# Reciprocal square roots of the recurrent stage: a GpSimd power in place of VectorE's Newton iterations

**Profiler page.** The page is one execution under the profiler, slowest core; times in us unless marked ns, Lnnn a source line. Parts: engine busy times, 40 slices in busy tenths (PEclk is TensorE's granted clock), DMA queues, the critical chain, the costliest instruction groups (busy, mean ns, idle before and its releaser), DMA issues. The chain is left out here.

```text
span 4745.6 us, 47591 instructions
## 1 busy us (share of the span) xinstructions
PE 3907.0 (82%) x16000; PEld 1862.3 (39%) x16000; DVE 2988.1 (63%) x4588; ACT 1521.5 (32%) x3119; POOL 1496.8 (32%) x1119
## 2 busy tenths in 40 slices
PE   6877878588787969878787976669999998998999
PEld 3443435333333333333333333224544543543453
DVE  4756757549997878888797888606603811840660
ACT  5665748311211211111111211015504612631550
POOL 1010110138666656565656665411002002001100
PEclk9988989889898979989898977789999999999999
DMA  5040313110011110101111110132112112211211
GB/s 133 14 82 28 69 38 58 73 45 18 27 45 54 53 62 20 62 26 44 45 45 53 37 53 18 45 140 77 44 65 82 51 58 81 64 55 64 75 45 64
DMA packets 115500, 262.06 MB, mean 55 GB/s; under 512 B 20512, under 2 KB 74656, under 8 KB 97696
## 3 DMA queue, kind: packets, MB, share of 16 engines
q1 hardware_dynamic: 113648, 254.24, 17.4%
q10 hardware_dynamic: 1584, 4.47, 0.3%
HBM read 215.12 MB, written 43.52 MB: 55 GB/s over the span
## 5 line engine op out<-in xcount | busy, mean ns | idle before, releaser
L1320 POOL TENSOR_TENSOR rw_S<-rw_S,rw_recept 128x512 f32<-128x512 f32 x512 | 727.3, 1428 | 601.4 <-DVE rw_S L1053 541.8
L1053 DVE TENSOR_TENSOR_SCAN rw_S<-rw_decay,rw_s,rw_kv 128x512 f32<-128x512 f32 x512 | 818.2, 1616 | 9.0
L977 PE MATMUL psum<-rw_xf,rw_w 128*128 128x512 f32 x1280 | 600.6, 619 | 11.1 <-DVE rw_xf L1163 6.4
L1815 POOL TENSOR_TENSOR l_part<-l_part,l_parts 128x512 f32<-128x512 f32 x48 | 55.4, 1154 | 1141.8 <-ACT l_parts L1767 1141.8
L435 ACT ACTIVATE l_p<-l_nz,l_nmax 128x512 f32<-128x512 f32 x512 | 365.7, 717 | 58.0 <-DVE l_nmax L371 56.7
L1784 ACT ACTIVATE l_p<-l_nz,l_nmax 128x1024 f32<-128x1024 f32 x256 | 294.7, 1151 | 247.6 <-DVE l_nmax L1707 245.8
L977 PEld LDWEIGHTS psum<-rw_xf,rw_w 128*128 128x128 f32 x1280 | 246.2, 198 | 324.1 <-issue 310.5
L277 PE MATMUL psum<-ident,l_p 128*128 128x128 f32 x2048 | 324.6, 283 | 48.0 <-ACT l_pT L427 44.2
L371 DVE CUSTOM_DVE_ANT_0 l_nz<-psum,l_mask 128x512 f32<-128x512 f32 x512 | 332.2, 685 | 41.8 <-PE psum L287 27.5
L901 PE MATMUL psum<-rw_value_parts,rw_pick 32*128 32x512 f32 x1024 | 216.7, 507 | 150.7 <-DVE rw_kv L1047 91.3
L1047 DVE TENSOR_TENSOR rw_kv<-psum,rw_key 128x1024 f32<-128x1024 f32 x256 | 312.5, 1221 | 31.0 <-PE psum L901 21.6
(11 more groups left out here) (205 smaller groups left out, 6277.5 us busy)
## 6 DMA issues: line engine op xcount, KB each, us to landing
rw_w<-in_rw_w SPq DMA_DIRECT2D x64, 1024.0 KB, 4.8
l_stack<-k_parts SPq DMA_DIRECT2D x384, 64.0 KB, 1.9
l_stack<-in_l_m SPq DMA_DIRECT2D x32, 512.0 KB, 3.5
k_parts<-l_parts SPq DMA_DIRECT2D x36, 384.0 KB, 2.5
q_parts<-l_parts SPq DMA_DIRECT2D x32, 384.0 KB, 4.1
l_qs<-q_parts SPq DMA_DIRECT2D x96, 128.0 KB, 4.4
l_stack<-q_parts SPq DMA_DIRECT2D x384, 32.0 KB, 1.8
rw_xf<-x_scratch SPq DMA_DIRECT2D x8, 1024.0 KB, 6.9
```

Of the source, the lines that this page charges most:

```text
L977: mm = pe_.matmul(ps, weight[:, k, m * P:(m + 1) * P], x[:, k, :], start=k == 0, stop=k == CT - 1)
L1053: dve_.tensor_tensor_scan(S[:, T % SLOTS, 1:L + 1], side["decay"][:, g, :], kvb[:, T % 2, :], s0[:, item % B, g, j:j + 1], ALU.mult, ALU.a ...
L1320: pool_.tensor_tensor(S[:, T % SLOTS, 0:L], S[:, T % SLOTS, 0:L], sides[item % 2]["recept"][:, g, :], ALU.mult).then_inc(sem["rS_ready"], 1)
```

**Old kernel.**

| | before |
|---|---|
| time, median of 3 runs | 4743.32 us (4741.09 to 4743.92) |
| profiled execution: time, span | 4747.23 us, 4745.6 us |
| mean granted TensorE clock | 0.899 |
| VectorE busy, whole span | 2988.1 us (63%) |
| TensorE busy, whole span | 3907.0 us (82%) |
| GpSimd busy, whole span | 1496.8 us (32%) |
| ScalarE busy, whole span | 1521.5 us (32%) |

**Task.**

```python
def _ln(x, w, b):
    m = jnp.mean(x, axis=-1, keepdims=True)
    v = jnp.mean((x - m) ** 2, axis=-1, keepdims=True)
    return (x - m) * jax.lax.rsqrt(v + EPS) * w + b        # EPS = 1e-5

xa = _ln(x, ln1_w, ln1_b)            # front norm; then token shift, mixing, r, k, v, g, decay w
...
def step(s, inp):
    k_l, v_l, w_l, r_l = inp
    a = k_l[..., :, None] * v_l[..., None, :]
    out = jnp.einsum('bhs,bhst->bht', r_l, faaaa * a + s)
    s_new = a + w_l[..., None] * s
    return (s_new, out)
_, outs = jax.lax.scan(step, s0, seq)
y = outs.transpose(1, 0, 2, 3)       # 4 x 512 tokens x 32 heads x 16
gm = jnp.mean(y, axis=-1, keepdims=True)
gv = jnp.mean((y - gm) ** 2, axis=-1, keepdims=True)
y = ((y - gm) * jax.lax.rsqrt(gv + EPS)).reshape(B, L, C) * gn_w + gn_b   # group norm
x = x + y * g @ Wo.T
xc = _ln(x, ln2_w, ln2_b)            # back norm; then the channel mixing
...
```

**Modification.** For every reciprocal square root in the recurrent stage, ScalarE now writes variance plus epsilon to SBUF (from PSUM for the group norm), GpSimd raises it to the power of a tile filled with -0.5, and the consumer waits for GpSimd. VectorE keeps the statistics and the scaling. The group norm's power stands one step ahead of where its last Newton iterations stood, and the four steps behind it come one event earlier. The front and back norms use the same kind of chain, at the place of the second of their three steps. Semaphores are added for the new hand-overs.

```diff
--- before.py
+++ after.py
@@ -482,8 +482,8 @@
 COSTS = {"split": 0.0, "stats": 0.0, "rsqrt": 0.0, "turn": 0.6, "ffn_mix": 0.0, "xx": 0.0, "lora": 3.4, "rank": 3.4, "decay": 0.9,
          "mix": 0.9, "gemm": 3.4}
 GROUP_STEPS = 10
-TAKE_Y, COEF, ADD_Y, CENTRE, VAR, NEWTON, TURN_R, SPREAD_R, SCALE_Y, GATE_Y = range(GROUP_STEPS)
-GROUP_AT = (1, 5, 5, 8, 10, 11, 14, 15, 16, 16)
+TAKE_Y, COEF, ADD_Y, CENTRE, VAR, RSTD, TURN_R, SPREAD_R, SCALE_Y, GATE_Y = range(GROUP_STEPS)
+GROUP_AT = (1, 5, 5, 8, 10, 10, 13, 14, 15, 15)
 
 
 def norm_units(where, item):
@@ -669,7 +669,7 @@
 def taker(e):
 
     if e[0] == "group":
-        return ACT_TAKES if e[3] in (CENTRE, TURN_R) else DVE_TAKES
+        return ACT_TAKES if e[3] in (CENTRE, VAR, TURN_R) else DVE_TAKES
     if e[0] == "gemm":
         return {W_O: DVE_TAKES, W_FV: DVE_TAKES, W_G: BOTH_TAKE}.get(e[2], ACT_TAKES)
     return DVE_TAKES if e[0] == "mix" else ACT_TAKES
...
@@ -759,10 +759,11 @@
         tb = sb("rw_tb", [P, L])
         hu = sb("rw_hu", [P, 2, P])
         rT = sb("rw_rT", [LT * HPT, P])
-        rstd = sb("rw_rstd", [P, 3, LT * HPT])
+        rstd = sb("rw_rstd", [P, 2, LT * HPT])
         stats = sb("rw_stats", [P, LT, 6])
         mv = sb("rw_mv", [P, LT, 2])
-        nstd = sb("rw_nstd", [P, 3, LT])
+        nstd = sb("rw_nstd", [P, 2, LT])
+        exponent = sb("rw_exponent", [P, LT * HPT])
         pick = sb("rw_pick", [P, 4, P], F32R)
         value_parts = sb("rw_value_parts", [P, 2, 2, L], F32R)
         places = sb("rw_places", [P, 56])
...
@@ -826,6 +827,7 @@
             chain.settle()
             chain.step(dve_.scalar_tensor_tensor(centre[:, :], centre[:, :], -1.0 / RS, ident[:, :], ALU.mult, ALU.add))
             chain.step(dve_.memset(tmb[:, :], 0.0))
+            chain.step(dve_.memset(exponent[:, :], -0.5))
             chain.step(dve_.memset(dT[:, :], 0.0))
             sem.zero()
 
@@ -1053,40 +1055,14 @@
                 dve_.tensor_tensor_scan(S[:, T % SLOTS, 1:L + 1], side["decay"][:, g, :], kvb[:, T % 2, :],
                                         s0[:, item % B, g, j:j + 1], ALU.mult, ALU.add).then_inc(sem["state_ready"], 1)
 
-            def newton(y, u, v):
-                chain.settle()
-                chain.step(dve_.scalar_tensor_tensor(u, y, -0.5, y, ALU.mult, ALU.mult))
-                chain.settle()
-                chain.step(dve_.scalar_tensor_tensor(u, u, 1.0, v, ALU.mult, ALU.mult))
-                chain.settle()
-                return dve_.scalar_tensor_tensor(y, u, 1.5, y, ALU.add, ALU.mult)
-
-            def guess(y, u, v):
-                chain.settle()
-                chain.step(dve_.tensor_single_scalar(u.bitcast(I32), v.bitcast(I32), 1, ALU.arith_shift_right))
-                chain.settle()
-                chain.step(dve_.tensor_scalar(y.bitcast(I32), u.bitcast(I32), -1.0, float(0x5F3759DF), ALU.mult, ALU.add))
-
             def group(e):
                 item, g, step = e[1:]
                 side = sides[item % 2]
-                v, y, u = (rstd[:, i, :] for i in range(3))
                 if step == COEF:
                     tile = ("group", item, g, COEF)
                     dve_.wait_ge(sem["ring_mm"], counts("ring_mm", *tile))
                     dve_.tensor_tensor(ta[:, :], bank[5 + counts.tile[tile] % 3], side["value"][:, g, :],
                                        ALU.mult).then_inc(sem["ring_dve"], 1)
-                elif step == VAR:
-                    tile = ("group", item, g, VAR)
-                    dve_.wait_ge(sem["ring_mm"], counts("ring_mm", *tile))
-                    dve_.tensor_scalar(v, bank[5 + counts.tile[tile] % 3][:, 0:LT * HPT], 1.0 / RS, 1e-5, ALU.mult,
-                                       ALU.add).then_inc(sem["ring_dve"], 1)
-                    dve_.wait_ge(sem["ring_dve"], counts("ring_dve", *tile))
-                    guess(y, u, v)
-                    chain.step(newton(y, u, v))
-                elif step == NEWTON:
-                    chain.step(newton(y, u, v))
-                    newton(y, u, v).then_inc(sem["rstd_ready"], 1)
                 elif step == SPREAD_R:
                     tile = ("group", item, g, SPREAD_R)
                     dve_.wait_ge(sem["ring_mm"], counts("ring_mm", *tile))
@@ -1105,24 +1081,17 @@
             def norm_rsqrt(e):
                 where, item, _, n = e
                 x = xw if where == "back" else xn
-                v, y, u = (nstd[:, i, :] for i in range(3))
                 if n == 0:
                     chain.settle()
                     for m in range(LT):
-                        chain.step(dve_.bn_aggr(mv[:, m, :], stats[:, m, :]))
-                    chain.settle()
-                    chain.step(dve_.tensor_scalar_add(v, mv[:, :, 1], 1e-5))
-                    guess(y, u, v)
-                elif n == 1:
-                    chain.step(newton(y, u, v))
-                    chain.step(newton(y, u, v))
-                else:
-                    chain.step(newton(y, u, v))
-                    chain.settle()
+                        aggregated = dve_.bn_aggr(mv[:, m, :], stats[:, m, :])
+                    aggregated.then_inc(sem["norm_variance"], 1)
+                elif n == 2:
+                    dve_.wait_ge(sem["norm_rstd"], counts("norm_rstd", where, item))
                     if where == "back" and item + 2 < ITEMS:
                         dve_.wait_ge(sem["ring_mm"], counts("ring_mm", "gemm", item + 2, W_R, CT - 1))
                     for m in range(LT):
-                        scaled = dve_.tensor_scalar(xn[:, m, :], x[:, m, :], mv[:, m, 0:1], y[:, m:m + 1], ALU.subtract, ALU.mult)
+                        scaled = dve_.tensor_scalar(xn[:, m, :], x[:, m, :], mv[:, m, 0:1], nstd[:, 1, m:m + 1], ALU.subtract, ALU.mult)
                     scaled.then_inc(sem["norm_scaled"], 1)
 
             def ffn_mix(e):
@@ -1233,6 +1202,22 @@
                     act_.activation(side["recept"][:, g, :], tb[:, :], ACT.Identity, scale=vector(item, V_GNW, g),
                                     bias=vector(item, V_GNB, g)).then_inc(sem["y_scaled"], 1)
 
+            def group_variance(e):
+                item, g, _ = e[1:]
+                act_.wait_ge(sem["ring_mm"], counts("ring_mm", *e))
+                if item or g:
+                    before = item * CT + g - 1
+                    act_.wait_ge(sem["rstd_ready"], counts("rstd_ready", before // CT, before % CT))
+                act_.activation(rstd[:, 0, :], bank[5 + counts.tile[e] % 3][:, 0:LT * HPT], ACT.Copy,
+                                scale=1.0 / RS, bias=1e-5).then_inc(sem["ring_act"], 1)
+
+            def norm_shifted(e):
+                where, item = e[:2]
+                act_.wait_ge(sem["norm_variance"], counts("norm_variance", where, item))
+                if counts("norm_rstd", where, item) > 1:
+                    act_.wait_ge(sem["norm_rstd"], counts("norm_rstd", where, item) - 1)
+                act_.activation(nstd[:, 0, :], mv[:, :, 1], ACT.Copy, bias=1e-5).then_inc(sem["norm_shifted"], 1)
+
             def turn(e):
                 where, item, _, c = e
                 vw, vb = (V_LN2W, V_LN2B) if where == "back" else (V_LN1W, V_LN1B)
...
@@ -1333,6 +1322,12 @@
                     pool_.wait_ge(sem["y_taken"], counts("y_taken", item, g))
                     pool_.wait_ge(sem["ring_dve"], counts("ring_dve", "group", item, g, COEF))
                     pool_.tensor_tensor(ta[:, :], ta[:, :], tb[:, :], ALU.add).then_inc(sem["y_summed"], 1)
+                elif step == RSTD:
+                    pool_.wait_ge(sem["ring_act"], counts("ring_act", "group", item, g, VAR))
+                    if item or g:
+                        before = item * CT + g - 1
+                        pool_.wait_ge(sem["ring_mm"], counts("ring_mm", "group", before // CT, before % CT, TURN_R))
+                    pool_.tensor_tensor(rstd[:, 1, :], rstd[:, 0, :], exponent[:, :], ALU.pow).then_inc(sem["rstd_ready"], 1)
                 elif step == GATE_Y:
                     y = side["recept"][:, g, :]
                     pool_.wait_ge(sem["y_scaled"], counts("y_scaled", item, g))
@@ -1374,6 +1369,13 @@
                     pool_.wait_ge(sem["ring_dve"], counts("ring_dve", *e))
                     pool_.tensor_tensor(xw[:, m, :], xw[:, m, :], receptance(m), ALU.add).then_inc(sem["x_ready"], 1)
 
+            def norm_rstd(e):
+                where, item = e[:2]
+                pool_.wait_ge(sem["norm_shifted"], counts("norm_rstd", where, item))
+                if counts("norm_rstd", where, item) > 1:
+                    pool_.wait_ge(sem["norm_scaled"], counts("norm_rstd", where, item) - 1)
+                pool_.tensor_tensor(nstd[:, 1, :], nstd[:, 0, :], exponent[:, 0:LT], ALU.pow).then_inc(sem["norm_rstd"], 1)
+
             for e in events:
                 if e[0] == "recur":
                     recur(e[1])
...
```

(14 more changed lines are left out.)

**Forecast.** VectorE was taken as the stage's busiest engine (1616 of 1920 us). It gives back 92 + 70 = 162 us, less 40 us for TensorE's waits: -122 us, so 4621 us, 8 in 10 between 4565 and 4730.

**Outcome.** Change in run time: -1.1%.

| | before | after |
|---|---|---|
| time, median of 4 runs each | 4743.62 us | 4691.34 us (4687.12 to 4693.43) |
| ratio to before | | 0.9887, 95% interval 0.9872 to 0.9903 |
| span of the profiled execution | 4745.6 us | 4687.8 us |
| VectorE busy | 2988.1 us | 2766.6 us |
| GpSimd busy | 1496.8 us | 1737.6 us |

The kernel is 52 us faster. VectorE lost 222 us of busy time and GpSimd gained 241 us. The change sits in the recurrent stage: counted from 920 us to 57 to 59 us behind its last scan it went from 2160 to 2108 us, and what follows it took 1666 and 1660 us.

What follows compares the result with a forecast made beforehand.

Steps and rivals of the forecast that it cites:

- forecast gain of 122 us: Recurrent stage, 1040 to 2960 us: VectorE gives back 162 us, less 40 us for TensorE's waits, a sum of -122 us.
- the price of the powers at nothing: GpSimd in the stage: 29 powers of 128x32 and 13 of 128x4 fill free time, end few waits; nothing added.
- VectorE's chains cost time: VectorE in the stage: two chains of tiny dependent instructions take 233 us, 92 us work and 141 us waiting for GpSimd.
- a power takes up to 3 us: GpSimd's new powers: at up to 3 us each, guessed from a 1420 ns product and a 318 ns copy.
- GpSimd's 723 us of idle time would take the powers in: GpSimd in the stage: the powers fill about 100 of its 723 free us and end few waits.
- half of the Newton chain's waiting, 70 us, would pass to the scans: VectorE: of 141 us waiting for GpSimd, half passes to the scans, leaving 92 + 70 = 162 us given back.
- new waits would cost 40 us: TensorE, 376 us free in the stage: its ring of banks ends more waits once VectorE is quicker; 40 us taken off.
- The rival: GpSimd's 128x32 power takes 8 us, VectorE's scans stand still behind it: adds 256 us, 4877 us; slower overall given 0.14.

**Why the forecast gain of 122 us came out as 52 us.**

**The main cause: the power on GpSimd takes 5.44 us for 128x32, and GpSimd's idle time no longer hid it.** The prediction put the price of the powers at nothing. With the powers replaced by products that take 0.25 us, everything else alike, the kernel took 4622.5 us instead of 4691.3 us. With such products and an unused power behind each, so that the norm's result was early but GpSimd as loaded (1758.0 us busy, against 1737.6 us after the change), it took 4687.7 us. So the 69 us that are missing are mostly the price of GpSimd's load. What is left for the late result is 4 us by these two times, and by an estimate some 12 us if GpSimd's load costs 0.37 us a microsecond (worked out below): the change has 155 us more of it than the kernel with products, which makes 57 of the 69 us. The price shows on TensorE: between the kernel with products and the one with the unused power the steps grew by 64 us, 49 us in which TensorE stood idle and 15 us by which the same matmuls took longer, at a granted clock of 0.87 instead of 0.88. In one place after the change TensorE stood 4.68 us for a power, and the eight matmuls behind it took 5.48 us at a granted clock of 0.65, against 3.70 us for the next eight at 1.00. What the clock is worth in all was not separated.

**That VectorE's chains cost time, and that taking them away frees it, was right.** VectorE's busy time fell by 222 us in the whole execution, and with products in place of the powers the kernel was 121 to 123 us faster than before. The change also made four steps of the group norm one event earlier and let ScalarE empty the variance; what these two are worth beside the chains no run separates.

**That a power takes up to 3 us was wrong.** No power stood in the trace before, and the nearest rows were a 128x512 product of 1.42 us and a 128x4 copy of 0.32 us; from neither can the price of a power be read. The 42 powers of the stretch at 3 us each would have been 126 us and not the about 100 us of the prediction, and they took 160.5 + 14.1 = 175 us. Measured are 1.02 us for 4 columns, 1.64 us for 8 and 5.44 us for 32, about 0.16 us a column, where a product of the same 32 columns takes 0.25 us. The Trainium skill, "GPSIMD Engine Reference", section "Elementwise — side-by-side cycle accounting", puts a two-input elementwise instruction on GpSimd at about 2.6 cycles an element of a 1.2 GHz clock. An estimate from that page is 32 x 2.6 / 1.2 = 69 ns for 32 columns beside the fixed cost of an instruction: the product of 0.25 us is compatible with it, the power lies far above it, and here the measurement decides.

**That GpSimd's 723 us of idle time would take the powers in was the step that failed most.** In the kernel as it stood they would have cost little: unused powers beside the kept Newton chains raised GpSimd's busy time by 213 us and the time by 11 us, helped by the chains beside them, which got 23 us shorter. But 518.6 us of that idle time ended with VectorE's scans. Once VectorE is relieved, the scans come sooner, GpSimd's wait before the products of the scans shrinks from 578 to 337 us in the steps of the stage, and both engines are busy for about 1410 of 1865 us. From there a microsecond of load on GpSimd costs about 0.37 us: one long unused power behind each product added 175 us of load and 65 us of time, the same power in four pieces, in all longer, 228 us and 84 us (4706.1 us).

**That half of the Newton chain's waiting, 70 us, would pass to the scans was wrong.** The mean of the 512 scans went from 1616 to 1606 ns. Over the same steps, before and after, VectorE's busy time (the third number behind the length) fell by 214 us, from 1679.75 to 1466.08:

```profile
1035.00:3021.00 1986.00, 1592.27 (x5195) 666.57 (x5195) 1679.75 (x1820) 329.22 (x658) 1245.36 (x900) 0.86 0.12 42
1034.00:2970.00 1936.00, 1589.20 (x5199) 663.20 (x5200) 1466.08 (x1293) 336.83 (x702) 1474.36 (x941) 0.87 0.12 42
```

The chains had filled 243 us there, so some 29 us passed on, and to other instructions than the scans: one kind of mixing product rose from a mean of 862 to 1152 ns (56 of them), one kind of the norms' scaling from 543 to 788 ns (24 of them).

**That new waits would cost 40 us was mis-sized.** VectorE's idle time in the stage (counted from 920 us, so 2160 us long before, 2108 us after and 2040 us with products) went from 427 to 597 us, +170 us. With products for powers it is 514 us, +87 us. So two misses cancel in the sum: without the power VectorE gave back 207 us of busy time instead of 162, and waits took back 87 us instead of 40, which leaves 120 us. That the forecast of 122 us agrees with the run with products is partly luck.

**The rival, that VectorE's scans would stand still behind a slow power, did not happen.** All 64 scans that started while one of the 32 powers of 128x32 was under way took 1.25 to 1.29 us, and the shortest of all 512 took 1.25 us. Three of them stand inside this one power:

```profile
2173.02 2.46 DVE L1055 TENSOR_TENSOR_SCAN rw_S<-rw_decay,rw_s,rw_kv 128x512 f32<-128x512 f32 x2
...
2176.78 1.28 DVE L1055 TENSOR_TENSOR_SCAN rw_S<-rw_decay,rw_s,rw_kv 128x512 f32<-128x512 f32 x1
...
2172.41 5.45 POOL L1330 TENSOR_TENSOR rw_rstd<-rw_rstd,rw_exponent 128x32 f32<-128x32 f32 x1
```

Four of the 32 powers took 6.35 us instead of 5.43 to 5.45 us, and these four are the ones that started while a scan was under way. The Trainium skill, "SBUF — State Buffer", section "Who interferes with whom", says that a VectorE instruction with two SBUF inputs contends with a GpSimd instruction that reads SBUF, and that the one that comes second is blocked until the other has finished. The tiny Newton instructions agree with it where GpSimd works on a product: in the trace before, all 70 of those on the group norm's tile with two SBUF inputs that started inside one ended 0.05 us behind it. One of them took 1.15 us instead of 0.19 us beside a product of 1.29 us:

```profile
1300.96 0.19 DVE L1060 SCALAR_TENSOR_TENSOR rw_rstd<-rw_rstd 128x32 f32<-128x32 f32 x1
1301.19 1.15 DVE L1062 SCALAR_TENSOR_TENSOR rw_rstd<-rw_rstd 128x32 f32<-128x32 f32 x1
...
1300.99 1.29 POOL L1320 TENSOR_TENSOR rw_S<-rw_S,rw_recept 128x512 f32<-128x512 f32 x1 [2.65 <-DVE rw_S L1053]
```

The power does not agree with it, and here the measurement decides: no scan was held, and where unused powers stood beside the kept chains, all 236 such Newton instructions that started inside a 128x32 power took 0.17 to 0.19 us. Why the power spares them is open.

**Where the gain came from.** With the front and back norms put back on VectorE and only the group norm on GpSimd, the kernel took 4701.0 us: the norms are worth about 10 us of the 52 (the intervals of the two ratios overlap), for 58.5 us of VectorE's busy time and against their own 17 us of powers on GpSimd. The rest comes with the group norm.

**What to carry to other kernels.**

Before work is moved to an engine that looks idle, ask what it idles for: if it waits for the engine that is to be relieved, its slack shrinks as the change saves time, and a load that was nearly free before has a price after. Price the instruction itself first, by one that stands in a trace or by a run with an unused copy of it, since the operation can matter far more than the shape (5.44 us for a power, 0.25 us for a product). An unused copy in the kernel before can mislead, too: here it cost 11 us, and 65 us where the chains were gone and only products stood in for the powers.

**What the runs showed of the hardware.**

GpSimd's power of two fp32 tiles took 1.02, 1.64 and 5.44 us for 4, 8 and 32 columns on 128 partitions, and the same time with real variances and with a constant base (5.44 us both). VectorE instructions with two SBUF inputs ran undelayed beside such a power (64 scans of 1.25 to 1.29 us, 236 Newton instructions of 0.17 to 0.19 us), while those that started inside a GpSimd product of two SBUF tiles were held to its end (70 of 70 Newton instructions). After the change the four powers that started while a scan was under way took 6.35 us instead of 5.44 us.
